# First attention of a two-layer transformer: two PSUM banks for the maximum's scores and three for the exponentials' scores, in place of three and two

## The diff under test

The number of banks of the two rings of scores is exchanged. `score_bank` and `read_before`, which derive from it the bank of each block or unit and what it waits for, are as before.

```diff
@@ -60,7 +60,7 @@
 SPLIT_WEIGHTS = ("w_k0", "w_q0", "w_v0")
 LIMBS = 3
 LOW_LIMB = (1, 2)
-A_BANKS, B_BANKS = 3, 2
+A_BANKS, B_BANKS = 2, 3
 FIN_AFTER = (1, 2)
 HALF_BEFORE = (0, 2)
```

## What the kernel has to compute

```python
def _L0_attn_ref(x, w_qkv, b_qkv, w_out, b_out):   # x is the layernorm of the input
    q, k, v = split(x @ w_qkv + b_qkv)             # 16 heads of 8 features each
    scores = einsum('bhid,bhjd->bhij', q, k) / sqrt(8)
    scores = where(j >= i, scores, -inf)
    attn = softmax(scores, axis=-1)
    out = einsum('bhij,bhjd->bhid', attn, v)
    return out @ w_out + b_out
```

## Where the time went without the edit

| | before |
|---|---|
| median of 3 runs | 2002.9 us (2000.55 to 2005.94) |
| profiled execution | 2004.36 us, span 2002.6 us |
| TensorE matmul busy | 1845.3 us (92%) |
| VectorE busy | 1392.7 us (70%) |
| ScalarE busy | 1002.9 us (50%) |
| GpSimd busy | 557.7 us (28%) |
| first attention, about | 30 to 830 us of the span |

### Profiler output for the unedited kernel

One profiled execution on the slowest core, in us unless ns is written; L12 is line 12 of the kernel. 1 busy time (PEld: TensorE's weight loads), 2 busy tenths in 40 slices (PEclk: granted clock), 3 DMA queues, 4 the chain that ended last, 5 costly groups with the idle time before them and its releaser, 6 DMA issues. The chain is left out here.

```text
span 2002.6 us, 40952 instructions
## 1 busy us (share of the span) xinstructions
PE 1845.3 (92%) x11608; PEld 1360.1 (68%) x11609; DVE 1392.7 (70%) x3332; ACT 1002.9 (50%) x1920; POOL 557.7 (28%) x614
## 2 busy tenths in 40 slices
PE   3999999999999999739999959999999999999996
PEld 2566666665666666527888847888888887788785
DVE  5888888888888877489655526666666666666655
ACT  1555555555555555423233325555555555555552
POOL 2222222222222222116400023333333333333321
PEclk9999999999999999869999979999999999999998
DMA  5262222222222223015422210000000000000000
GB/s 151 91 199 65 65 63 63 63 63 63 63 63 63 63 63 106 1 33 179 151 74 73 72 57 6 12 11 10 10 10 10 10 10 10 10 10 10 10 6 11
DMA packets 106334, 105.51 MB, mean 53 GB/s; under 512 B 13576, under 2 KB 76424, under 8 KB 106024
## 3 DMA queue, kind: packets, MB, share of 16 engines
q1 hardware_dynamic: 102184, 96.44, 15.9%
q0 software_dynamic: 4096, 8.40, 1.3%
HBM read 58.58 MB, written 46.14 MB: 52 GB/s over the span
## 5 line engine op out<-in xcount | busy, mean ns | idle before, releaser
L490 ACT ACTIVATE probs<-ps_b 128x512 f32<-128x512 f32 (+1 forms) x704 | 364.5, 561 | 334.4 <-PE ps_b L321 326.1
L550 DVE TENSOR_REDUCE neg_part<-ps_a 128x4 f32<-128x512 f32 x640 | 406.5, 684 | 55.5 <-PE ps_a L300 51.8
L300 PE MATMUL ps_a<-k_z,q_pk 128*128 128x512 f32 x640 | 316.4, 497 | 10.4 <-DVE neg_part L550 10.3
L685 POOL TENSOR_SCALAR_AFFINE_SELECT probs<-probs 128x512 f32<-128x512 f32 x256 | 163.7, 640 | 558.6 <-ACT probs L490 558.6
L321 PE MATMUL ps_b<-q_max,k_z 128*128 128x512 f32 (+3 forms) x1024 | 286.4, 335 | 6.6 <-ACT probs L490 5.8
L321 PEld LDWEIGHTS ps_b<-q_max,k_z 128*128 128x128 f32 x1024 | 182.1, 189 | 72.2 <-ACT probs L490 52.6
L337 PE MATMUL ps_o<-probs,v_pk 128*32 128x512 f32 (+3 forms) x2048 | 190.9, 445 | 0.0
L300 PEld LDWEIGHTS ps_a<-k_z,q_pk 128*128 128x128 f32 x640 | 123.1, 192 | 56.3 <-DVE neg_part L550 41.1
L1461 PE MATMUL ps<-xn,phi_k 128*128 128x130 f32 x1024 | 118.5, 276 | 0.0
L1461 PEld LDWEIGHTS ps<-xn,phi_k 128*128 128x128 f32 x1024 | 116.0, 191 | 0.1
L1657 DVE TENSOR_TENSOR h<-ps,silu 128x512 f32<-128x512 f32 x80 | 55.3, 691 | 85.2 <-ACT silu L1546 78.9
(11 more groups left out here) (287 smaller groups left out, 3916.8 us busy)
## 6 DMA issues: line engine op xcount, KB each, us to landing
k_z<-k_scratch SPq DMA_DIRECT2D x256, 48.0 KB
q_pk<-q_scratch SPq DMA_DIRECT2D x256, 48.0 KB
k_scratch<-kq_hi SPq DMA_DIRECT2D x32, 256.0 KB, 2.8
q_scratch<-kq_hi SPq DMA_DIRECT2D x32, 256.0 KB, 2.8
x_sorted<-zeros SPq DMA_DIRECT2D x12, 512.0 KB, 4.7
x_in<-x_sorted SPq DMA_DIRECT2D x24, 256.0 KB, 2.7
y_sorted<-y_go SPq DMA_DIRECT2D x24, 256.0 KB, 2.3
k_scratch<-kq_lo SPq DMA_DIRECT2D x16, 256.0 KB, 2.8
```

The costliest lines, as they stand in the source:

```text
L300: pe.matmul(bank, q_pk[:, ga, s * P:(s + 1) * P], k_z[:, ga, :, kb * P:(kb + 1) * P], start=kb > s, stop=True, skip_group_check=True).then ...
L490: act.activation(probs[:, s % 2, h0:h0 + heads, 0:n], ps_b[score_bank(B_BANKS, UNITS, g, u)][:, 0:heads * n].rearrange("p (h c) -> p h c", ...
L550: dve.tensor_reduce(neg_part[:, ga % 2, s, :, kb], ps_a[score_bank(A_BANKS, BLOCKS, ga, k)][:].rearrange("p (h c) -> p h c", h=GH), AX.X, ...
L685: pool.affine_select(out=diag, in_=diag, compare_op=ALU.is_ge, fill=0.0, base=0, pattern=[[0, GH], [-1, P]], channel_multiplier=1).then_in ...
```

## Forecast, written ahead of the run

The prediction took TensorE's in-order stream in the first attention as the bound; step losses of 3.5, 0.5 and 0.6 us sum to 4.6 us per batch, 74 us for 16, net of removed waits: 2075 us, range 2035 to 2095.

## Timing with the edit

Run time went up by 3.6%.

The changed kernel takes 2073.38 us (median of 4 runs, 2072.5 to 2076.04) against 2002.2 us before in the same session: ratio 1.0355, 95% interval 1.0337 to 1.0373, so 71 us or 3.6% slower. The profiled execution's span is 2072.0 us.

What follows compares the result with a forecast made beforehand.

Steps and rivals of the forecast that it cites:

- What bounds the stage: First attention, 300 to 800 us: TensorE busy 491.54 of 500 us, so every wait of its in-order stream lengthens the kernel.
- The size of one step: Step with BN statistics: score 6 starts 2.2 us later, probs-times-V loses net 1.7 to 2.0 us.
- The sum over a batch: All four steps of the first attention: 4.6 us lost for a batch, net of the removed waits.
- the two steps with statistics: Steps g = 0 and g = 2, score 6 waiting behind layer-norm statistics on VectorE: 3.5 us lost together.
- an addition stands in the same place: Step g = 1: a 0.7 us addition of V stands where the statistics do elsewhere; net loss 0.5 us.
- the step with g = 3: Reductions start late there, so scores 2 and 6 wait longer; net loss 0.6 us.
- would not double in the following step: VectorE catches up during probs-times-V, so a step's loss doesn't double in the next; TensorE never regains it.
- what the exponentials' third bank is worth: Removes nearly all exponential waits on TensorE, 29.2 us in 500: at most 47 us, or 2.9 us per batch.
- The forecast's subtraction: Statistics step: from score 6's 2.2 us delay the two removed waits (0.32 and 0.2 us) are taken, net 1.7 to 2.0.
- the forecast's other case: VectorE, without backlog, reaches its statistics before TensorE needs score 6; only removed waits count: about 1960 us; chance of faster 0.05.
- multiplied an inner batch by 16: First attention: 4.6 us for a batch taken for all 16 batches, 74 us.
- the later stages: Stages other than the first attention: claimed not to change.

## Looking back

### Why the prediction was right, and which term was not

The change gave the ring of the maximum's scores two PSUM banks in place of three, and that of the exponentials' scores three in place of two. The forecast was 2075 us, in a range of 2035 to 2095; 2073.4 us were measured. A batch of the first attention runs in four steps (g = 0 to 3), and in each step TensorE computes ten maximum scores, numbered 0 to 9, which VectorE reduces one by one.

**The main cause.** With two banks TensorE may issue maximum score k only when VectorE has reduced score k-2. VectorE works in program order, and in two of a batch's four steps (g = 0 and g = 2) layer-norm statistics stand between the reductions of scores 3 and 4, ahead of the one that score 6 now needs. TensorE was 98% busy in this stage (300 to 800 us) before the change; now its weight load for score 6 waited for 1.95 us in the g = 2 step looked at, where the longest of its waits for a reduction had been 1.1 us before. A kernel with two banks for either ring took 1.0357 times the time of the kernel before, the changed one 1.0355: the maximum's ring alone makes the whole loss. With the statistics moved behind the reductions of scores 4 to 6 (and the normalisation that follows them moved by one part of the step), and the banks as changed, the ratio fell to 1.0133, while the same move with the old banks left it at 1.0001. So 44 of the 71 us are the meeting of the short ring with the statistics in front of it, nearly all of them as idle time of TensorE and about 4.6 by a lower clock behind that idling (told in the last section).

**What bounds the stage** was said to be TensorE's in-order stream. Right: over the program its matmuls are busy for 5.4 us less than before (1839.9 against 1845.3 us), it is idle for 74.8 us more, and the difference is the 69.4 us by which the span grew.

**The size of one step.** For a g = 2 step the forecast put score 6 about 2.2 us and the product with V 1.7 to 2.0 us later; counted from the step's first reduction they came 2.34 and 2.05 us later. The sum over a batch was put at 4.6 us, and an ordinary batch in the middle loses 4.59: 3.63 in the two steps with statistics (forecast 3.5), 0.33 where an addition stands in the same place (0.5), 0.63 in the step with g = 3 (0.6). That these losses would not double in the following step held too: the step behind g = 0 lost only 0.33 us.

**The mistake: what the exponentials' third bank is worth.** The forecast said that a third bank removes nearly all of the exponentials' waits, 29.2 us in 500, and credited up to 47 us to it. These waits did vanish, but the third bank was not needed for it: with two banks for either ring they fell from 52.6 to 7.7 us in the whole program (5.1 with the third bank), and no time was lost. While TensorE waits in front of a maximum score, ScalarE empties its two banks. The forecast's subtraction was arithmetically sound (the old waits do end where the new one begins), but it gave the wrong reason: beside two banks for the maximum's scores the third one is worth nothing, as the ratios differ by 0.0002, well inside either interval. Whether it would be worth something beside three banks for the maximum's scores stays open. So does the forecast's other case, a time near 1960 us if VectorE reached its statistics before TensorE needed score 6: VectorE did not, and no run had three banks for either ring, which with the three banks of ps_o and ps_m would make nine, and PSUM has eight.

**Left out of the sum.** The forecast multiplied an inner batch by 16. The copies of the attention output show 65.6 us between the first and the last, not 74. By the same copies the first batch lost 2.1 us and the last but one 2.2, and the three intervals of the last batch came out 1.2 us shorter than before: the first has no statistics at g = 2 yet, the last two have none at g = 0, and at the end no maximum scores are left to compute. The 65.6 us hold about 4.6 that the forecast did not foresee, from a lower TensorE clock in three steps (told in the last section). 6.3 us more arose before the first copy, which the forecast had not looked at by itself, and the later stages took 2.5 us less. These terms nearly cancel, so part of the closeness of 2075 to 2073.4 is luck.

**What is left** of the loss with the statistics moved is 1.7 us for a batch. By the step lengths 0.8 of it is in the two steps whose statistics were moved, chiefly in front of scores 2 and 6: they still wait 0.87 and 0.50 us for the reductions themselves in a step with g = 0, where TensorE was idle for 0.20 and 0.19 us in front of them before the change (scores 3 and 4 wait 0.30 and 0.39 us, and waited 0.37 and 0.30). The other 0.9 is in the two steps whose other VectorE work was not moved; in those with g = 3 the longest wait for a reduction is 1.6 us, and was 1.1 before the change. That part was read from the trace, not taken away by a run.

The Trainium skill, "Perfetto Trace Analysis", section "Optimization Strategy", reads the same gap repeating on the engine that should be saturated as a possible lack of PSUM for the next tile. The trace agrees: a gap of 1.84 to 1.96 us came back with each statistics step of the inner batches, and taking a bank away had made it.

### To carry to other kernels

In this kernel the depth that the ring of buffers needed was set by its consumer's program, not by the mean load of the consumer: look for the longest piece of other work that stands between two consecutive uses of the ring, and count how many buffers bridge it. VectorE was busy for only 70% of the program before the change, and for 80% of the time from 300 to 800 us, yet one bank less cost 3.6%. And before counting a bottleneck's small waits as a gain from deeper buffering of one ring, ask whether another wait in the same in-order stream would hide them: here one that came first let the other consumer catch up.

### What the hardware showed

The same idling seems to have had a small second price that I had not expected. Right after the wait of 1.95 us in the changed kernel the granted TensorE clock was 0.50 from 517.1 to 519.4 us, that is 1.2 GHz instead of 2.4, and the product with V took 1.94 us where it had taken 1.07. Windows view of the changed kernel:

```profile
517.10:519.40 2.30, 2.30 (x11) 0.55 (x11) 1.61 (x5) 0.66 (x2) 0.70 (x1) 0.50 0.00 0
735.80:738.80 3.00, 3.00 (x15) 1.90 (x15) 2.02 (x4) 0.82 (x2) 0.60 (x1) 0.55 0.00 0
790.40:793.50 3.10, 3.10 (x14) 1.02 (x13) 1.86 (x6) 0.87 (x2) 0.63 (x1) 0.56 0.00 0
```

A wait of the same length one batch earlier left the clock at full speed, and the product with V took its usual time:

```profile
462.07 0.19 PEld L300 LDWEIGHTS ps_a<-k_z,q_pk 128*128 128x128 f32 x1 [1.96 <-DVE neg_part L550]
...
462.85 1.06 PE L337 MATMUL ps_o<-probs,v_pk 128*32 128x512 f32 x8
```

Before the change the clock was 1.00 from 70 to 830 us. The changed kernel has these three drops in it, between its first and its last copy of the attention output. Each made its g = 2 step some 1.5 us longer (15.2 instead of 13.68), so they explain about 4.6 of the 71 us. The kernel with two banks for either ring had two such drops (the granted clock was 0.72 from 193 to 199 us and 0.66 from 412 to 417), and the one with the statistics of g = 0 alone moved had one (0.83 from 450 to 460 us). All six came right behind a g = 2 wait of 1.93 to 1.97 us; the two kernels in which the statistics of g = 2 were moved as well, and the kernel before, have none between these copies. So the 44 us that came back with both statistics moved include these 4.6. That the wait is the cause is likely but not shown, as most waits of the same length were followed by no drop. The Trainium skill, "TensorE: Matmul & The Clock Gate", section "What's actually happening", tells of the same two levels, set by how busy the engine has been; the trace agrees, though 1.9 us waits in most other steps left the clock at full speed.
